# Half of the V projection moved from the prologue into four attention passes, and the work after attention of three query chunks moved into the last pass

## The diff under test

The prologue projects V of heads 0 to 7 alone. V of heads 8 to 15 is computed inside passes 0 to 3, one 128-row tile in each slot of 15 steps, as a side block of eight matmuls that VectorE copies out and that is stored to scratch at once; the fifth pass reads it back piece by piece as it becomes complete. The first two groups of rows that pass 0 needs are read back from scratch before the last V store, and no longer behind all the stores. The squares of K and Q are taken at the start of a slot, and side work is spread evenly over a slot by its cost. In the last pass the first row's attention moves to the front, and then the side blocks are the tail's: head turns (T) and output projections (P) of row tiles 0 to 11, turns of the normalised rows (X) 0 to 9, the gates (G), and both expert products (M, E) of the first chunk. What is left for the tail is the projection of tiles 12 to 15 and the experts of three chunks, reordered, with four PSUM banks for them.

```diff
+def third(h, s):
+
+    if s < 4:
+        return ("Q", h + 1, s), 8
+    if s < 8:
+        return ("NQ", h + 1, s - 4), 1
+    if s < 12:
+
+        more = (8, 1, 0, 0)[s - 8] if h + 1 < HP else 0
+        return ("C1", h, s - 8), 16 + more
+    return ("C2", h, s - 12), 16
...
+    def spread(h, a, todo, room, least=0.0):
+
+        whole = max(least, sum(n * cost.get(name[0], 1.0) for name, n in todo))
+        spent = 0.0
+        for name, n in todo:
+            runs = {}
+            for m in range(n):
+                j = a + int(room * spent / whole)
+                lo, _ = runs.get(j, (m, m))
+                runs[j] = lo, m + 1
+                spent += cost.get(name[0], 1.0)
+            for j in sorted(runs):
+                at(j, h, name, *runs[j])
+
+    for h in range(HP - 1):
+        for g in range(NG):
+            todo = [(("K", h + 1, g), 8)]
+            if g:
+                todo.append((("NK", h + 1, g - 1), 1))
+            if h < VPASS:
+                todo.append((("V", h, g), 8))
+            todo.append(third(h, g))
+            spread(h, SLOT * g + 1, todo, SLOT - 1, SLOT - 1)
+        at(241, h, ("NK", h + 1, NG - 1), 0, 1)
+        at(245, h, ("BC", h + 1), 0, 2)
+        at(248, h, ("C3", h), 0, 1)
+
+
+    h = HP - 1
+
+    def turns(*tiles):
+        return [(("T", t), 8) for t in tiles]
+
+    def rows(*tiles):
+        return [(("X", t), 8) for t in tiles]
+
+    def projected(*tiles):
+        return [(("P", t, f), 8) for t in tiles for f in range(2)]
+    spread(h, 1, [(("C1", h, i), 16) for i in range(4)], 30)
+    spread(h, 38, [(("C2", h, i), 16) for i in range(4)], 21)
+    at(62, h, ("C3", h), 0, 1)
+    spread(h, 67, [(("G", 0), 8), (("G", 1), 8)] + turns(0, 1) + projected(0)
+           + [(("G", 2), 1)] + projected(1) + [(("G", 3), 1)] + turns(2, 3)
+           + projected(2) + [(("G", 4), 1), (("P", 3, 0), 8), (("G", 5), 1),
+                             (("P", 3, 1), 8)] + rows(0, 1), 61)
+    spread(h, 131, turns(4, 5) + rows(2, 3) + projected(4, 5)
+           + [(("M", c), 8) for c in range(NE)] + turns(6, 7)
+           + projected(6, 7) + rows(4, 5), 61)
+    spread(h, 195, turns(8, 9) + rows(6, 7) + [(("E", k), 4) for k in range(8)]
+           + projected(8, 9) + turns(10, 11) + projected(10, 11) + rows(8, 9),
+           59)
+    return b, steps
+
...
-            else:
-                e.wait_ge(pr_done, BLK["Q" if s < NQC else "K", hp, s] + 1)
+                e.wait_ge(v_mm, 4 * (s + 1))
+                return
+            e.wait_ge(pr_done, max(BLK["Q" if s < NQC else "K", hp, s],
+                                   BLK.get(("V", hp - 1, s), 0)) + 1)
...
 
             def v_store(g):
-                e.wait_ge(vev, 8 * (g + 1))
+                e.wait_ge(vev, 4 * (g + 1))
                 e.dma_start(
-                    out=vscr[:, :, g * 520:(g + 1) * 520].rearrange(
+                    out=vscr[0:4, :, g * 520:(g + 1) * 520].rearrange(
                         "h p x -> p h x"),
-                    in_=vst[:, (g % 2) * 4160:(g % 2) * 4160 + 4160].rearrange(
-                        "p (h x) -> p h x", h=HP)).then_inc(d_vo[g % 2], 16)
+                    in_=vst[:, (g % 2) * 2080:(g % 2) * 2080 + 2080].rearrange(
+                        "p (h x) -> p h x", h=4)).then_inc(d_vo[g % 2], 16)
+
+            def v_store_late(m):
+
+                h, s = divmod(m, NG)
+                kt = 4 * s + h
+                e.wait_ge(pr_free, BLK["V", h, s] + 1)
+                e.dma_start(
+                    out=vscr[4:8, :, kt * VW:(kt + 1) * VW].rearrange(
+                        "h p x -> p h x"),
+                    in_=vst2[m % 2].rearrange("p (h x) -> p h x", h=4)
+                    ).then_inc(d_v2[m % 2], 16)
 
             def vb_load(hp, j):
 
                 for i in range(2):
-                    e.wait_ge(d_vo[i], 16 * (2 * j + 2))
+                    if hp < 4:
+                        e.wait_ge(d_vo[i], 16 * (2 * j + 2))
+                    elif hp == 4:
+                        e.wait_ge(d_v2[i], 16 * (24 + 2 * j + 2))
+                    else:
+                        e.wait_ge(d_v2[i], 16 * 32)
                 e.dma_start(out=Vb[hp % 2][:, j * 2080:(j + 1) * 2080],
                             in_=vscr[hp, :, j * 2080:(j + 1) * 2080]
                             ).then_inc(d_vb[j], 16)
+            def xg_load(n):
+
+                group_used(e, n - 3)
+                e.dma_start(out=xg_of(n // NG, n % NG)[:], in_=xscr[n % NG]
+                            ).then_inc(d_xg[n % 3], 16)
             x_load(0)
...
+                if g + 1 == NG:
+                    e.wait_ge(d_sp[0], 16 * 5)
                 e.dma_start(out=xscr[g], in_=xg_of(0, g)[:]).then_inc(
                     d_sp[g % 3], 16)
                 if g:
                     v_store(g - 1)
                 if g >= 5 and g % 4 == 1:
                     vb_load(0, g // 4 - 1)
+
+
+            for i in range(2):
+                e.wait_ge(d_sp[1 + i], 16 * 5)
+                xg_load(NG + i)
             v_store(NG - 1)
             vb_load(0, 3)
-            for i in range(3):
-                e.wait_ge(d_sp[i], 16 * (6 if i == 0 else 5))
+            e.wait_ge(d_sp[0], 16 * 6)
             for n in range(NG, HP * NG):
                 hp, s = divmod(n, NG)
-                group_used(e, n - 3)
-                e.dma_start(out=xg_of(hp, s)[:], in_=xscr[s]).then_inc(
-                    d_xg[n % 3], 16)
+                if n >= NG + 2:
+                    xg_load(n)
                 cs_load(n)
-                if s == 2:
+                m = n - NG - 3
+                if 0 <= m < VPASS * NG:
+                    v_store_late(m)
+                if s == 6:
                     if hp == 1:
                         e.wait_ge(d_vo[0], 16 * 8)
                         e.wait_ge(d_vo[1], 16 * 8)
                     else:
-                        e.wait_ge(o_done, STEPS * (hp - 1))
+                        e.wait_ge(o_done, STEPS * (hp - 1) + KT)
                         e.wait_ge(pr_done, BLK["C2", hp - 2, 3] + 1)
-                    for j in range(4):
-                        vb_load(hp, j)
+                    if hp != VPASS:
+                        for j in range(4):
+                            vb_load(hp, j)
+
+                m -= 1
+                if m // NG == VPASS - 1 and m % 4 == 3:
+                    vb_load(VPASS, m % NG // 4)
             for tt in range(NT):
-                e.wait_ge(f_add, 2 * (tt + 1))
+                if tt < 4:
+                    e.wait_ge(pr_free, BLK["E", 2 * tt + 1] + 1)
+                else:
+                    e.wait_ge(f_add, 2 * (tt - 3))
                 e.dma_start(out=out[tt * 128:(tt + 1) * 128, :],
-                            in_=xo[tt % 3][:]).then_inc(d_out[tt % 3], 16)
-            for i in range(3):
-                e.wait_ge(d_out[i], 16 * (6 if i == 0 else 5))
+                            in_=xp[slot(tt)][:]).then_inc(d_out[slot(tt)], 16)
+            for i in range(NTE):
+                e.wait_ge(d_out[i], 32 if i < 4 else 16)
 
 
         def gpsimd_program(e):
...
-            for fc in range(2):
-                e.dma_start(out=wv_s[:, fc * 4096:(fc + 1) * 4096],
-                            in_=wv[:, fc * 4096:(fc + 1) * 4096]
-                            ).then_inc(d_wv, 16)
+            for t in (vst[:, 0:4160], vst2[0][:], vst2[1][:]):
+                e.memset(t.rearrange("p (k x) -> p k x", x=65)[:, :, 64:65],
+                         1.0).then_inc(consts, 1)
+            e.wait_ge(d_x[3], 16)
+            e.dma_start(out=wv_s[:, 0:4096], in_=wv[:, 0:4096]
+                        ).then_inc(d_wv, 16)
 
...
-                    v = (4 * g + tl) * 2 + fc
-                    wait_pos(e, vev, v - 3)
-                    for c in range(CH):
-                        i = e.matmul(
-                            VP[v % 4][:],
-                            xg_of(0, g)[:, c * 512 + tl * 128:
-                                        c * 512 + tl * 128 + 128],
-                            wv_s[:, fc * 4096 + c * 512:
-                                 fc * 4096 + c * 512 + 512],
-                            start=(c == 0), stop=(c == CH - 1))
-                    i.then_inc(v_mm, 1)
+                v = 4 * g + tl
+                wait_pos(e, vev, v - 3)
+                for c in range(CH):
+                    i = e.matmul(
+                        VP[v % 4][:],
+                        xg_of(0, g)[:, c * 512 + tl * 128:
+                                    c * 512 + tl * 128 + 128],
+                        wv_s[:, c * 512:c * 512 + 512],
+                        start=(c == 0), stop=(c == CH - 1))
+                i.then_inc(v_mm, 1)
...
+            def tail_side(name, lo, hi):
+
+                kind, tt = name[0], name[1]
+                if lo == 0:
+                    block(*name)
+                p = bank(*name)
+                if kind == "T":
+                    if lo == 0:
```

(272 more changed lines are left out.)

593 lines of the change are left out of this document (227 added, 366 removed).

## The computation

```python
def reference(x, w_qkv, w_proj, b_proj, Wr, A, Bw):   # x (2, 8192, 1024) f32
    # attention: 16 heads of 64
    t = layernorm(x)
    q, k, v = heads(t @ w_qkv)
    q, k = rope(q), rope(k)
    p = softmax(q @ k.T / 8)
    x = x + (p @ v) @ w_proj + b_proj
    # experts: 8 of rank 64, two of them on by the sequence's first token
    t = layernorm(x)
    gates = softmax(top2(t[:, 0] @ Wr.T))
    mid = einsum('blh,erh->belr', t, A)
    y = einsum('be,belh->blh', gates, einsum('belr,ehr->belh', mid, Bw))
    return x + t + y
```

## Baseline

| what | value |
|---|---|
| median of 3 runs | 2603.84 us (2601.47 to 2606.01) |
| the profiled execution's own time | 2603.34 us |
| its span, slowest core | 2601.5 us (the others 2593.8 to 2597.9) |
| busy: TensorE, ScalarE, VectorE, GpSimd | 2312.9, 2267.4, 700.8, 486.9 us |
| exponentials (line 1305) | 2048, busy 2066.9 us |
| V projection (line 550) | 1024 matmuls, busy 231.6 us |
| granted TensorE clock, mean by core | 0.984 to 0.989 |
| data moved by DMA | 301.17 MB |

### Its profile

The page is one execution under the profiler, slowest core; times in us unless marked ns, Lnnn a source line. Parts: engine busy times, 40 slices in busy tenths (PEclk is TensorE's granted clock), DMA queues, the critical chain, the costliest instruction groups (busy, mean ns, idle before and its releaser), DMA issues.

```text
span 2601.5 us, 66454 instructions; the slowest of 8 cores (2593.8 to 2601.5 us)
## 1 busy us (share of the span) xinstructions
PE 2312.9 (89%) x25425; PEld 1176.1 (45%) x25425; DVE 700.8 (27%) x1534; ACT 2267.4 (87%) x2390; POOL 486.9 (19%) x392
## 2 busy tenths in 40 slices
PE   3999979899989998999899989998999898778887
PEld 2444434444444444444444444444444444444443
DVE  4676512221221222112211221122212210000465
ACT  2444469999999999999999999999999999999632
POOL 1211112111211121122112211221112111000242
PEclk9999989999999999999999999899999999999999
DMA  7899853234323332333233333332323222000132
GB/s 201 255 253 273 233 168 123 99 112 134 122 99 108 105 124 99 111 103 123 99 117 97 122 99 119 95 122 99 113 93 123 99 83 66 2 2 2 42 114 81
DMA packets 93288, 301.17 MB, mean 116 GB/s; under 512 B 9131, under 2 KB 25645, under 8 KB 75958
## 3 DMA queue, kind: packets, MB, share of 16 engines
q1 hardware_dynamic: 88662, 277.54, 33.2%
q0 software_dynamic: 4320, 19.40, 3.4%
HBM read 265.18 MB, written 42.21 MB: 118 GB/s over the span
## 4 chain that ended last, share of the span: by engine, by line
PE 45%; ACT 41%; issue 9%; DVE 3%; DMA 2%; ACTq 1%; SPq 0%; POOL 0%; DVEq 0%; POOLq 0%
ACT PT L1305 40%; PE O L639 11%; PE S L619 11%; PE VP L550 9%; PE PR L504 6%; PE PR L658 1%; PE MO L807 1%; PE PTX L540 1%; DMA x<-xb 1%; PE PP L771 1%; PE PR L513 1%; ACTq L303 1%; PE MO L795 1%; DVE bnb L882 1%; DVE PT L1127 1%
## 5 line engine op out<-in xcount | busy, mean ns | idle before, releaser
L1305 ACT ACTIVATE PT<-S,Mb 128x1024 bf16<-128x1024 f32 x2048 | 2066.9, 1228 | 20.4 <-PE S L622 20.1
L619 PE MATMUL S<-Qb,Kb 64*128 64x512 bf16 x2048 | 775.2, 379 | 205.7 <-ACT PT L1305 158.6
L639 PE MATMUL O<-Vb,PT 128*128 128x65 bf16 x16384 | 862.3, 196 | 2.6 <-DVE oqm L1022 1.8
L639 PEld LDWEIGHTS O<-Vb,PT 128*128 128x128 bf16 x16384 | 618.0, 98 | 468.8 <-issue 468.8
L622 PE MATMUL S<-Qb,Kb 64*128 64x512 bf16 x2048 | 801.2, 391 | 0.0
L417 POOL TENSOR_TENSOR t<-sh,sin 128x512 f32<-128x512 f32 x160 | 204.3, 1277 | 1619.5 <-DVE sh L914 1619.4
L619 PEld LDWEIGHTS S<-Qb,Kb 64*128 64x128 bf16 x2048 | 189.6, 93 | 628.0 <-issue 622.8
L504 PE MATMUL PR<-xg,wkq 128*128 128x512 bf16 x1280 | 458.9, 384 | 14.0 <-DMA xg<-xscr 12.8
L914 DVE LOAD_MASK_SELECT sh<-PR x160 | 2.2, 14 | 909.3 <-PE PR L504 909.3
L550 PE MATMUL VP<-Kb,xg 128*128 128x512 bf16 x1024 | 231.6, 379 | 0.0
L1256 ACT CAST Vb<-VP 128x512 bf16<-128x512 f32 x128 | 75.9, 593 | 155.3 <-PE VP L550 155.3
(11 more groups left out here) (125 smaller groups left out, 1012.1 us busy)
## 6 DMA issues: line engine op xcount, KB each, us to landing
xg<-xscr SPq DMA_DIRECT2D x112, 1024.0 KB, 7.6
x<-xb SPq DMA_DIRECT2D x64, 512.0 KB, 9.0
cos<-cosK SPq DMA_DIRECT2D x128, 256.0 KB, 2.8
sin<-sinK SPq DMA_DIRECT2D x128, 256.0 KB, 3.3
vscr<-Vb SPq DMA_DIRECT2D x16, 1040.0 KB, 11.0
Vb<-vscr SPq DMA_DIRECT2D x32, 520.0 KB, 7.8
xscr<-xg SPq DMA_DIRECT2D x16, 1024.0 KB, 8.8
xres<-xb POOLq DMA_DIRECT2D x16, 512.0 KB, 3.8
```

Of the source, the lines that this page charges most:

```text
L619: e.matmul(s[:, 0:512], k[0:64, kt * 128:(kt + 1) * 128], q[0:64, qc * 512:(qc + 1) * 512], start=True, stop=True, tile_position=(0, 0))
L639: i = e.matmul(OA[ab][:, j * 65:(j + 1) * 65], PT[J % 4][:, ab * 512 + j * 128: ab * 512 + (j + 1) * 128], Vb[h % 2][:, kt * VW + ab * 65: ...
L1305: e.activation(out=PT[J % 4][:], in_=S[J % 2][:], func=AF.Exp, bias=Mb[h % 2][:, qc:qc + 1], scale=LAM).then_inc(exp_done, 1)
```

## Timing with the edit

Faster: a run takes 3.2% less time than it did.

The changed kernel took 2517.97 us against 2602.65 us (medians of the undisturbed runs, which the comparison and every time below use). The ratio is 0.9678, 95% interval 0.9663 to 0.9692: 3.2% faster. The prediction was 2459 us with a range of 2428 to 2492; the time lies above it. In the profiled execution the changed kernel's cores span 2503.9 to 2521.1 us.

A forecast was written before the change was run, and what follows sets the result against it. TensorE, VectorE and DMA were taken to bound the prologue, ScalarE the passes. From 2604 us: 60 off (prologue), 13 off (hand-over), 12 added (passes), 84 off (tail), giving 2459 us, range 2428 to 2492.

The forecast's parts named there:

- Direction and tail: Whole kernel faster by over 0.2%, chance 0.96; after attention, 256 matmuls and 10 turns left, about 82 us, 84 us saved.
- Prologue: Before attention: halved V matmuls, VectorE and DMA hold a 512-row group at about 14 us instead of 17.75, saving 60 us.
- TensorE's slack just holds this. I charge 4 us for passes 0 to 3, and 8 us for the last pass: Attention passes: ScalarE stays the limit, TensorE just fits the added side matmuls; 12 us lost in all.
- Hand-over to pass 0: Between prologue and pass 0: reading rows back before the last V store saves 13 us.
- The way to the other side: 128 side blocks sharing two PSUM banks each delay exponentials 1.15 us: 147 us lost, 2606 us; chance of slower 0.02.

## Looking back

### Why the prediction was right in direction and too low by 59 us

**What made the kernel faster** is the work after attention that moved under the exponentials: the tail fell from 167.3 to 73.1 us, and the last pass grew by 21.9, from 258.8 to 280.7. With all of V put back in the prologue and the rest of the change left, the kernel took 2522.2 us, a ratio of 0.9692 to the kernel before, against 0.9678 for the whole change. So the tail carries the result, with a first pass that fell from 272.4 to 261.3 us in that run (the earlier read-back of rows was meant for this; it was not run alone), and the move of V carries almost nothing of it.

**Direction and tail: right.** The forecast counted 512 wide matmuls before and 256 after in the tail, and 84 us less; it was 94.2 less. In the remaining tail TensorE is busy 61.6 us of 73, so that 11 us are waits where the forecast had allowed 16.

**Prologue: right mechanism, size too large.** The forecast said that VectorE and the transfers would hold a group of 512 rows at 14 us instead of 17.75, and so took 60 us where the V matmuls alone would have said 110. Measured: -52.5 us, of which V's move gave 46.5 (from 333.0 to 286.5 us; the other 6 came with the rest of the change and were not taken apart). A group takes 15.3 us. VectorE is busy 81.03 of 100 us, and TensorE waits 47.7 us for its normalised rows; on the slowest core two loads of x, of 15.67 and 19.04 us, stand in the chain as well.

**The step that failed: "TensorE's slack just holds this. I charge 4 us for passes 0 to 3, and 8 us for the last pass".** This was the term for TensorE in the attention passes, with V's blocks in passes 0 to 3 and the tail's work in the last pass. The forecast balanced matmul time against the 1.00 us period of the exponentials as averages over a slot (15 steps). Four passes with V's blocks cost 39 us more than without them, about ten times what was charged, and the last pass grew by 21.9. The runs showed two causes, which together do not account for all of it:

- Bank hand-over. Side blocks alternate between two PSUM banks. V's first matmul waits until VectorE has shuffled and multiplied K out of the same PSUM bank (0.74 + 0.67 us), and the scores queue behind V; in slots 8 to 11 of a pass such a wait made an exponential about 0.9 us late, up to 1.29. With V ahead of K and the store of V early enough, the kernel took 2496.4 us against 2510.9 with K ahead, and the four passes were 13.8 us shorter, with no matmul removed. In the last pass two waits for rows that were not yet normalised did the same; turning them later took the pass from 280.7 to 275.9 us.
- Full steps. A step with two side matmuls takes TensorE 1.11 us from scores to scores (0.33 + 0.25 + 0.53), and the forecast's 1.7 matmuls a step in the slots with Q come mostly as two to a step. Only two score buffers separate the engines, so several such steps in a row are felt by ScalarE. The forecast had read one K matmul at 0.22 us but never added scores and outputs to it; leaving out half of V's matmuls lowered a pass from 270.1 to 266.5 us, 14 us over the four passes. The last pass has 82 steps that are longer by 0.04 to 0.15 us each on core 4, against 2 in the kernel before.

The two were measured one at a time and may overlap, so their sum is not shown. With V first and the early store, four passes still take 24 us more than without V's blocks, and how that divides between full steps and the shorter hand-overs that are left stays open. In the last pass 17 of the 21.9 us were not taken apart by a run.

**Hand-over to pass 0: mis-sized little.** The forecast gave 13 us for reading the first rows back before the last V store; with all of V in the prologue the pass fell by 11.1 us, from 272.4 to 261.3. In the whole change V's blocks hide it.

**The way to the other side** was named as a hand-over cost of 1.15 us in each of the 128 added or moved side blocks. The mechanism was real, at about 0.9 us in four slots of each pass with V and not in every block; it took back tens of microseconds and not the whole gain. The range up to 2492 us had given it no room.

The Trainium skill, "TensorE: Matmul & The Clock Gate", section "Back-to-back issue gap", states about 216 ns for an isolated wide matmul and about 131 ns in a stream with weight loads. Here the chain of waits of the kernel before has 16 matmuls of V in 3.45 us, weight loads between them, which is 0.216 us each; the trace agrees with the first figure and not with the second.

### What to carry to other kernels

Side work in an in-order engine's queue is free only if it neither waits nor overfills a step: add up everything the engine issues in one step (here 0.33 + 0.25 + 0.53 = 1.11 us against a period of 1.00) before calling the difference of busy times slack. When two banks alternate between blocks, ask who empties the bank two blocks back and how long that takes, and order the blocks so that a cheap one stands there; then look for the wait behind that (a staging buffer, a store queued behind an unrelated load). Moving work from a full stage into one that is nearly full gains little, 4 to 8 us here from 46.5; moving it out of a serial tail gained 94 and cost 22.

### What the runs showed that was not expected

A store that cost the changed kernel little became VectorE's largest wait by a change of order in another engine's queue: with V ahead of K and the store left behind the cosine and sine loads, VectorE waited 212.5 us for stores on core 4 and passes rose to 305 us, the kernel to 2652.9 us. The cosine and sine loads waited for the rotation of a later K block, and the store waited behind them in the same queue. Putting the store ahead of them in the queue brought the kernel to 2496.4 us.

In that order (2652.9 us) the granted clock of TensorE was lower while it waited often: its mean lay between the two levels of 1.2 and 2.4 GHz, at 0.93 of the higher. The window of core 4 in passes 1 to 3, for the instructions that use the exponent's bound, nearly all of them exponentials (start and end, length, busy us of ScalarE and count, clock, DMA share, GB/s):

```profile
600.00:1400.00 800.00, 682.18 (x665) 0.93 0.33 97
```

The same count for the changed kernel:

```profile
557.00:1357.00 800.00, 779.57 (x765) 0.99 0.45 114
```

There are 100 exponentials fewer in 800 us, and the mean clock is 0.93 instead of 0.99. Slower matmuls may then be part of the price of waiting; how much was not measured.
